# K and Q blocks stacked by common transfers in a four-layer graph network on eight cores

## The diff under test

Q's and K's high and low parts become one tile `kq` with four slots (K high, K low, Q high, Q low), and the two stacked tiles become one. One copy moves a block of K and the matching block of Q, 12 copies of twice the size per pair in place of 24. They begin when Q, K and the V product of the pair are all there; before, Q's 12 went as soon as Q was ready. The factor 1/sqrt(32) is multiplied into Wq and bq once by ScalarE (two more activations) and no longer into the exponential. The row maximum is written with its sign turned at once, so the small VectorE operation behind it (L865) goes, 16 in all; what it added for rows without any neighbour is added once to the bias `bo` by GpSimd. All five order lists are made anew; of them only the beginnings of two are shown.

```diff
--- before.py
+++ after.py
@@ -25,7 +25,7 @@
-STACK = 16 * 2 * 3 * R
+STACK = 16 * 3 * R
...
 ORDER = {
     "SP": """
-        stq.0 stk.0 stq.1 stk.1 stq.2 stk.2 stq.3 stk.3 out.0 out.1 out.2 out.3""",
+        st.0 st.1 st.2 st.3 out.0 out.1 out.2 out.3""",
...
     "PE": """
-        wh_0.0 wh_1.0 wh_0.1 g0a.0 wh_1.1 pt0.0 g0a.1 av0.0 wh_0.2 pt0.1 wh_1.2 x1T.0 av0.1 q.0 g0a.2 k.0 v.0 x1T.1 wh_0.3
-        wh_1.3 pt0.2 q.1 g0a.3 av0.2 v.1 pt0.3 k.1 s0.0 av0.3 s1.0 x1T.2 p0.0 q.2 k.2 o0.0 s0.1 s2.0 x1T.3 p1.0 v.2 p0.1 s1.1
...
+        wh_0.0 wh_1.0 wh_0.1 g0a.0 wh_1.1 pt0.0 g0a.1 av0.0 pt0.1 wh_0.2 wh_1.2 x1T.0 g0a.2 av0.1 q.0 wh_0.3 k.0 wh_1.3 pt0.2
+        v.0 x1T.1 av0.2 g0a.3 q.1 v.1 pt0.3 k.1 s0.0 x1T.2 s1.0 av0.3 q.2 p0.0 k.2 o0.0 x1T.3 s2.0 p1.0 v.2 s0.1 o1.0 p2.0 q.3
...
@@ -175,11 +175,11 @@
         att_out = sb("att_out", [P, 2 * D])
 
         top0, top2, top3 = sb("top0", [P, NG, 4, G]), sb("top2", [P, NG, 4, G, H2]), sb("top3", [P, NG, 4, G])
-        s1max, s1neg, s1sum, s1rec = (sb("s1" + n, [P, NG, 2, R]) for n in ("max", "neg", "sum", "rec"))
+        s1neg, s1sum, s1rec = (sb("s1" + n, [P, NG, 2, R]) for n in ("neg", "sum", "rec"))
         n_bn, n_mv = sb("n_bn", [P, NG, 5, G, 6]), sb("n_mv", [P, NG, 5, G, 2])
         n_ve, n_rs = (sb("n_" + n, [P, NG, 5, G]) for n in ("ve", "rs"))
 
-        UNITS = 15
+        UNITS, QS = 15, 11
 
         def at(i, unit, name, shape, dt=F32):
 
@@ -217,13 +217,15 @@
 
                 g.xt, g.xn = at(i, 0, "xt", halves), at(i, 1, "xn", flat)
                 wide = [P, G, D + 2]
-                g.xT, g.wh, g.kk = both_at(i, 2, "xT", halves), both_at(i, 4, "wh", wide), both_at(i, 6, "kk", halves)
-                g.x1T_, g.qq, g.p0 = both_at(i, 2, "x1T", halves), both_at(i, 4, "qq", halves), both_at(i, 7, "p0", [P, G, P])
+                g.xT, g.wh = both_at(i, 2, "xT", halves), both_at(i, 4, "wh", wide)
+                g.x1T_, g.p0 = both_at(i, 2, "x1T", halves), both_at(i, 7, "p0", [P, G, P])
                 g.val, g.xr = both_at(i, 8, "val", flat), at(i, 10, "xr", flat)
                 g.eT = at(i, 8, "eT", [P, G * P], F32R)
                 g.m0 = g.xt[:, 0].rearrange("p (g n) -> p g n", g=G)
 
-                g.ks, g.qs = (at(i, u, n, [3 * DH, R, C, G * P], F32R) for u, n in ((0, "ks"), (11, "qs")))
+                g.kq, g.stacks = at(i, 4, "kq", [P, 4, C * G * P], F32R), at(i, 0, "stacks", [3 * DH, UNITS, C * G * P], F32R)
+                g.ks, g.qs = (g.stacks[:, u:u + R].rearrange("p r (c n) -> p r c n", c=C) for u in (0, QS))
+                g.kk, g.qq = ([g.kq[:, k].rearrange("p (c n) -> p c n", c=C) for k in pair] for pair in ((0, 1), (2, 3)))
                 g.pT, g.sm, g.onat = both_at(i, 4, "pT", [P, R * P]), at(i, 6, "sm", [P, R, P]), at(i, 7, "onat", flat)
                 g.oT, g.x2n = both_at(i, 11, "oT", halves), at(i, 13, "x2n", flat)
 
@@ -241,7 +243,7 @@
 
                 g.e0, g.e3 = (tuple(t[:, :, D:] for t in pair) for pair in (g.wh, g.wh3))
                 g.top0, g.top2, g.top3 = top0[:, i], top2[:, i], top3[:, i]
-                g.s1max, g.s1neg, g.s1sum, g.s1rec = s1max[:, i], s1neg[:, i], s1sum[:, i], s1rec[:, i]
+                g.s1neg, g.s1sum, g.s1rec = s1neg[:, i], s1sum[:, i], s1rec[:, i]
                 g.bn, g.mv, g.ve, g.rs = n_bn[:, i], n_mv[:, i], n_ve[:, i], n_rs[:, i]
 
             def bank(g, k, *cols):
...
@@ -330,26 +332,20 @@
                 sp.dma_start(g.xt[:].rearrange("p c n -> p (c n)"), x_t[g.i]).then_inc(S[f"x_in{g.i}"], 16)
                 sp.dma_start(g.xn[:], xn_v[g.i]).then_inc(S[f"x_in{g.i}"], 16)
 
-            def stack(name, order):
-
-                def fn(g):
-                    src, to = (g.qq, g.qs) if name == "q" else (g.kk, g.ks)
-                    sp.wait_ge(S[name + "_hi"], g.all)
-                    sp.wait_ge(S[name + "_lo"], g.all)
-                    if name == "q":
-
-                        sp.wait_ge(S["W_lo"], list(SPLIT).index(("Wo", "Wh", "W3", "Wout")[g.i]) + 1)
-                        if g.i in (1, 3):
-                            sp.wait_ge(S["prep"], PREP.index("Wa" if g.i == 1 else "Wout_a") + 1)
-                    else:
-
-                        sp.wait_ge(S["v_ps"], g.all)
-                        sp.wait_ge(S["xr"], g.all)
-                    for j, which in enumerate(order):
-                        for r in range(R):
-                            sp.dma_start(f(to[DH * j:DH * (j + 1), r]), f(src[which][DH * r:DH * (r + 1)])) \
-                              .then_inc(S[f"stack{g.i}"], 16)
-                return fn
+            def stack(g):
+
+                for name in ("q_hi", "q_lo", "k_hi", "k_lo"):
+                    sp.wait_ge(S[name], g.all)
+                sp.wait_ge(S["W_lo"], list(SPLIT).index(("Wo", "Wh", "W3", "Wout")[g.i]) + 1)
+                if g.i in (1, 3):
+                    sp.wait_ge(S["prep"], PREP.index("Wa" if g.i == 1 else "Wout_a") + 1)
+
+                sp.wait_ge(S["v_ps"], g.all)
+                sp.wait_ge(S["xr"], g.all)
+                for j, which in enumerate((slice(0, 3, 2), slice(1, 3), slice(0, 4, 3))):
+                    for r in range(R):
+                        sp.dma_start(f(g.stacks[DH * j:DH * (j + 1), r:r + QS + 1:QS]), f(g.kq[DH * r:DH * (r + 1), which])) \
+                          .then_inc(S[f"stack{g.i}"], 16)
 
             def store(g):
                 sp.wait_ge(S["x4"], g.all)
@@ -372,7 +368,7 @@
             weights_in("Wout")
             load(turns[3])
             weights_in("W3")
-            rounds("SP", {"stq": stack("q", (0, 0, 1)), "stk": stack("k", (0, 1, 0)), "out": store})
+            rounds("SP", {"st": stack, "out": store})
             sp.wait_ge(S["out"], 16 * NG)
 
 
@@ -415,6 +411,10 @@
             def x1_plus(g):
                 pool.wait_ge(S["x1"], g.all)
                 pool.wait_ge(S["rows_in"], 16)
+                if g.first:
+                    pool.wait_ge(S["prep"], PREP.index("masks") + 1)
+                    nc.gpsimd.tensor_tensor(rowsb[:, 0], rowsb[:, 0], valid[:, 2:3].to_broadcast([P, D]), ALU.add).then_inc(S["bo"], 1)
+                    pool.wait_ge(S["bo"], 1)
                 nc.gpsimd.tensor_tensor(g.xr[:], g.xn[:], row["bo"], ALU.add).then_inc(S["xr"], 1)
 
             def n1(g):
@@ -480,6 +480,11 @@
                 def fn(g):
                     act.wait_ge(S[SPLIT[name] + "_in"], 16)
                     hi, _, src = main(name)
+                    if name == "Wq":
+                        act.wait_ge(S["cols_in"], 16)
+                        nc.scalar.activation(colsb[:, BQ], colsb[:, BQ], ACT.Identity, scale=SCALE).then_inc(S["Wq_scaled"], 1)
+                        nc.scalar.activation(src, src, ACT.Identity, scale=SCALE).then_inc(S["Wq_scaled"], 1)
+                        act.wait_ge(S["Wq_scaled"], 2)
                     nc.scalar.activation(hi, src, ACT.Identity).then_inc(S["W_hi"], 1)
                 return fn
 
@@ -548,13 +553,13 @@
 
             def probs(u):
                 def fn(g):
-                    act.wait_ge(S["sneg"], g.nth(f"s{u}"))
+                    act.wait_ge(S["smax"], g.nth(f"s{u}"))
 
                     if u:
                         act.wait_ge(S["p1_ps"], g.nth(f"p{u - 1}"))
                     for r in range(R):
                         last = nc.scalar.activation(g.sm[:, r], g.bank(u % 2, slice(r * P, (r + 1) * P)), ACT.Exp, bias=g.s1neg[:, u % 2, r:r + 1],
-                                             scale=SCALE, accum_out=g.s1sum[:, u % 2, r:r + 1])
+                                             accum_out=g.s1sum[:, u % 2, r:r + 1])
                     last.then_inc(S["s_p"], 1)
                 return fn
 
@@ -859,10 +864,8 @@
                 def fn(g):
                     w = u % 2
                     dve.wait_ge(S["s_ps"], g.nth(f"s{u}"))
-                    V.tensor_reduce(g.s1max[:, w], g.bank(w).rearrange("p (r n) -> p r n", r=R), AX, ALU.max) \
+                    V.tensor_reduce(g.s1neg[:, w], g.bank(w).rearrange("p (r n) -> p r n", r=R), AX, ALU.max, negate=True) \
                      .then_inc(S["smax"], 1)
-                    dve.wait_ge(S["smax"], g.nth(f"s{u}"))
-                    V.tensor_scalar(g.s1neg[:, w], g.s1max[:, w], -SCALE, valid[:, 2:3], ALU.mult, ALU.add).then_inc(S["sneg"], 1)
                 return fn
 
             def sums(u):
```

More of the change, by code:

```diff
@@ L54 @@
     "SP": """
-        stq.0 stk.0 stq.1 stk.1 stq.2 stk.2 stq.3 stk.3 out.0 out.1 out.2 out.3""",
+        st.0 st.1 st.2 st.3 out.0 out.1 out.2 out.3""",
     "POOL": """
-        x0.0 Wq.0 x0.1 Wk.0 Wv.0 Wo.0 x0.2 n0.0 xr.0 Wh.0 n0.1 x0.3 Wout.0 n0.2 xr.1 xr.2 w1.0 w2.0 n0.3 W3.0 xr.3 n1.0 x2.0
-        n1.1 x2.1 xb.0 xb.1 g2c0.0 g2c1.0 g2c0.1 g2c1.1 n1.2 n1.3 hh0.0 hh1.0 x2.2 hh2.0 hh3.0 xb.2 g2c0.2 g2c1.2 hh0.1 g2c0.3
-        hh1.1 g2c1.3 x2.3 xb.3 hh2.1 hh3.1 hh0.2 hh1.2 hh2.2 hh3.2 hh0.3 hh1.3 o3T.0 f1h.0 hh2.3 hh3.3 o3T.1 n2.0 f1h.1 n3.0
@@ L60 @@
```

(50 more changed lines are left out.)

## What the kernel has to compute

```python
q = split_heads(h @ Wq.T + bq)          # 8 heads of 32
k = split_heads(h @ Wk.T + bk)
v = split_heads(h @ Wv.T + bv)
scores = jnp.einsum('bhqd,bhkd->bhqk', q, k) * (1.0 / np.sqrt(32))
scores = jnp.where((adj == 0)[None, None, :, :], -jnp.inf, scores)
attn = jax.nn.softmax(scores, axis=-1)
out = jnp.einsum('bhqk,bhkd->bhqd', attn, v)
return out.transpose(0, 2, 1, 3).reshape(b, n, 256) @ Wo.T + bo
```

## The kernel as it stood

| | |
|---|---|
| time, median of 3 | 256.44 us (254.79 to 256.81) |
| profiled execution, its own time | 257.89 us |
| span of its slowest core (core 3) | 256.0 us |
| TensorE busy | 207.9 us, 81% |
| VectorE busy | 180.6 us, 71% |
| ScalarE busy | 151.6 us, 59% |
| GpSimd busy | 103.9 us, 41% |
| first stacking copy issued | 37.67 us |
| stacking copies | 96 of 64.0 KB, 2.0 us from issue to landing |

### One profiled run, no edit

How to read it: one execution, slowest core, us unless ns; L and a number is a source line. 1 busy time by engine, 2 the same in 40 slices (tenths; PEclk the granted TensorE clock), 3 DMA queues, 4 the chain that set the end, 5 groups by cost and what they waited for, 6 DMA issues and landing times. The chain is left out here.

```text
span 256.0 us, 4360 instructions; the slowest of 8 cores (249.9 to 256.0 us)
## 1 busy us (share of the span) xinstructions
PE 207.9 (81%) x1472; PEld 193.3 (76%) x1472; DVE 180.6 (71%) x524; ACT 151.6 (59%) x446; POOL 103.9 (41%) x111
## 2 busy tenths in 40 slices
PE   0038686957789699899999999999999999886760
PEld 0037585956789598899998999999999999774550
DVE  2463679699677555689679875555464487999895
ACT  2036638444457448179999689999679745632210
POOL 3064592635510000121813266448345636556431
PEclk9999798695799858999999999999999999999796
DMA  6999804434334332300000000000000000000004
GB/s 150 273 334 309 297 35 103 103 92 103 96 92 104 87 89 51 76 0 0 4 0 4 0 4 0 0 3 0 3 0 0 4 1 0 3 0 0 0 1 164
DMA packets 9254, 16.54 MB, mean 65 GB/s; under 512 B 2064, under 2 KB 4368, under 8 KB 8720
## 3 DMA queue, kind: packets, MB, share of 16 engines
q1 hardware_dynamic: 9232, 16.26, 22.3%
HBM read 8.92 MB, written 1.05 MB: 39 GB/s over the span
## 5 line engine op out<-in xcount | busy, mean ns | idle before, releaser
L556 ACT ACTIVATE sm<-ps,s1neg 128x128 f32<-128x128 f32 x64 | 22.9, 388 | 16.6 <-DVE s1neg L865 14.6
L404 POOL TENSOR_TENSOR n_ve<-n_mv,eps_t 128x2 f32<-128x2 f32 x20 | 4.2, 208 | 66.9 <-DVE n_mv L800 66.9
L442 POOL TENSOR_TENSOR hT_lo<-he,hT_hi 128x512 fp32r<-128x512 f32 x16 | 20.6, 1293 | 16.9 <-ACT hT_hi L618 16.9
L267 PE MATMUL ps<-w_lo,xT_hi 128*128 128x258 f32 x16 | 6.3, 392 | 18.6 <-DVEq L736 17.2
L267 PE MATMUL ps<-hT_lo,w_hi 128*128 128x256 f32 x64 | 18.5, 289 | 0.1
L267 PEld LDWEIGHTS ps<-w_lo,xT_hi 128*128 128x128 f32 x16 | 4.3, 267 | 18.8 <-issue 17.2
L267 PE MATMUL ps<-w_lo,hT_hi 128*128 128x258 f32 x64 | 18.4, 287 | 0.0
L945 DVE SCALAR_TENSOR_TENSOR he<-he,ps 128x512 f32<-128x512 f32 x16 | 10.9, 685 | 10.5 <-ACT he L489 10.4
L267 PE MATMUL ps<-val_lo,pT_hi 128*128 128x128 f32 x64 | 18.3, 285 | 0.0
L269 PE MATMUL ps<-val_hi,pT_hi 128*128 128x128 f32 x64 | 18.2, 284 | 0.0
L268 PE MATMUL ps<-val_hi,pT_lo 128*128 128x128 f32 x64 | 18.1, 283 | 0.0
(11 more groups left out here) (240 smaller groups left out, 864.2 us busy)
## 6 DMA issues: line engine op xcount, KB each, us to landing
qs<-qq_hi SPq DMA_DIRECT2D x32, 64.0 KB, 2.0
ks<-kk_hi SPq DMA_DIRECT2D x32, 64.0 KB, 2.0
xt<-in_x_t SPq DMA_DIRECT2D x4, 256.0 KB, 11.2
xn<-in_x_n SPq DMA_DIRECT2D x4, 256.0 KB, 13.7
raw_Wqkvo<-in_weights SPq DMA_DIRECT2D x1, 1024.0 KB, 9.0
att_h<-in_att_rows SPq DMA_DIRECT2D x2, 512.0 KB, 11.9
raw_Wh<-in_weights SPq DMA_DIRECT2D x1, 1024.0 KB, 16.1
raw_Wout<-in_weights SPq DMA_DIRECT2D x1, 1024.0 KB, 19.7
```

Source lines behind the costliest of these rows:

```text
L267: nc.tensor.matmul(dst, a[0], b[1], start=start, stop=False)
L404: nc.gpsimd.tensor_tensor(ve, var, eps_t[:], ALU.add).then_inc(S[n + "_rs"], 1)
L442: nc.gpsimd.tensor_tensor(g.hT[1][:, h], g.he[:, h % 2].rearrange("p (c n) -> p c n", c=C), f(g.hT[0][:, h]), ALU.subtract).then_inc(S["h_ ...
L556: last = nc.scalar.activation(g.sm[:, r], g.bank(u % 2, slice(r * P, (r + 1) * P)), ACT.Exp, bias=g.s1neg[:, u % 2, r:r + 1], scale=SCALE, ...
```

## Forecast, written ahead of the run

The prediction took SyncE's issuing of the stacking copies to set the pace; 5 us from the copies and some 3 us from shorter waits and a denser TensorE took 256.4 to 248.4 us, forecast as 248.5 us, between 242 and 254 us.

## On the chip

The kernel now needs 3.8% less time.

The kernel after takes 247.14 us (median of 4 runs, 245.64 to 259.95), the kernel before beside it 256.16 us. The ratio is 0.962, with a 95% interval of 0.954 to 0.970: 9.0 us less by the medians, 9.8 us by the ratio.

A forecast was written before the change was run, and what follows sets the result against it.

The forecast's parts named there:

- The issue time follows the number of copies, not their size: SyncE's queue: each stacking copy takes 0.61 us to issue whatever its size, so a pair's twelve take about 7.3 us.
- The rival: SyncE's queue: two-block copies issue twice as long, 14.6 us a pair, starting 2.4 us later; near 260 us; slower 0.07.
- Pair 0 is issued 5.1 us earlier, pair 1 3.7 us: SyncE's queue: with K ready at 40.1 and 58.0 us, the pairs are issued at about 47.4 and 65.3 us.
- 5 us from the copies: Stacking copies on SyncE: twelve instead of 24 per pair were counted as 5 us of the 8 us gain.
- 3 us from shorter waits behind the maxima and a denser TensorE at a better clock: Row maxima and TensorE: shorter waits and denser work at a better clock were counted as some 3 us.
- What is done before 107 us reached the end: TensorE: busy 111.83 of 113 us behind 107 us, so work done earlier before then should reach the end nearly whole.
- The scaling of Wq lies in the shadow of the loads: Start of the kernel: scaling Wq and adding to the bias lie ahead of the 38 to 107 us stretch.
- VectorE keeps the gain in bounds: VectorE, 38 to 107 us: busy 51.12 of 69 us, losing little but 16 small operations, it limits gains far beyond that.

## Looking back

### Why the forecast was right in size and wrong in its parts

The forecast was 248.5 us, 8 us faster: 5 us from halving the stacking copies, 3 us from shorter waits behind the row maxima and a denser TensorE. The kernel takes 247.14 us, 0.962 (0.954 to 0.970) of the time before.

**Main cause: the issuing of the copies, together with an order of work that uses the freed queue.** The 24 copies of a pair kept SyncE's queue issuing nearly without a break, and the scores waited for the last one. With 12 copies a pair takes 7.8 to 9.6 us. The copies halved alone gave 250.9 us (ratio 0.980). The new order lists, with the scale in Wq and the one-step maxima (together the folding) but with 24 copies, gave 262.4 us (1.022): there the queue issues from 45.60 to 109.15 us without a gap of more than 0.9 us. Both together give the 9 to 10 us. So neither part has a price of its own: halving the copies is worth 5 to 6 us in the old order and 15 us in the new one.

- *The issue time follows the number of copies, not their size.* Right: one copy of 64 KB took 0.575 us to issue before, one of 128 KB takes 0.597 us (medians). A pair's 12 take 7.8 to 9.6 us where 7.3 us were forecast, since a few single issues took up to 1.96 us; 24 took 14.9 us for pair 0 before. The rival, that a copy of two blocks takes twice as long to issue, is refuted. The Trainium skill, "DMA: Bandwidth & Descriptors", Rules for kernel authors, says to coalesce many small transfers into a large one; the trace agrees, since twice the bytes cost 0.4 us more to land (2.4 against 2.0 us) and 0.02 us more to issue. The Trainium skill, "DMA: Bandwidth & Descriptors", Issuing engines are not separate DMA queues, holds the sequencer's time to start a transfer to be usually small beside the transfer itself. Here it was not small in effect: a copy took 0.575 us to issue and 2.0 us from issue to landing, but several were under way at once while their issues followed one another, and so 24 issues per pair set the pace.
- *Pair 0 is issued 5.1 us earlier, pair 1 3.7 us.* For pair 0 wrong in the kernel after: it is issued by 52.46 us, 0.1 us earlier, since the new order has K's low part ready only at 44.44 us instead of 40.09 us (the first copy goes out at 44.5 to 47.3 us over the eight cores). With the copies halved in the old order it was issued by 46.97 us, as worked out. Pair 1 is as forecast in both, 65.16 and 64.46 us (forecast 65.3). The step that failed took the time at which K is ready from the old order and applied it to the new lists.
- *5 us from the copies.* Right for the copies alone (0.980 of 256.6 us is 5.1 us less), but that is only the part that the old order can use: there the queue then idles 24.0 us for the next pair's K and V, and TensorE from 38 to 107 us waits 1.4 us for copies instead of 5.0 us. In the kernel after the 5 us are not a term of their own, and the pair 0 from which they were worked out is no earlier; that the sum came close is in part luck.
- *3 us from shorter waits behind the maxima and a denser TensorE at a better clock.* Both happened, but the cause is the lists, to which the forecast gave no term, and they were worth about 5 us. ScalarE's wait for the maxima fell from 14.6 to 2.9 us (38 to 130 us). It was still 11.6 us with copies and folding in the old order, and 5.5 us with the copies and the new order without the folding: the lists took most of it. The times say the same. With copies and folding in the old order the kernel took 252.0 us (0.981), no less than with the copies alone; the kernel after with the folding taken out took 246.75 us (0.966), against 246.35 us (0.963) for the kernel after beside it. The folding is thus worth 0.4 to 0.9 us, inside both intervals; the lists make the step from 0.981 to 0.962. From 38 to 107 us TensorE, as a mean over the eight cores, was idle 12.7 us at a granted clock of 0.86 before, 10.9 us at 0.91 with the copies alone, 11.0 us at 0.90 with copies and folding in the old order, and 5.0 us at 0.96 after. What is done before 107 us reached the end, as forecast: TensorE was busy nearly without a gap from there to 220 us before (111.8 of 113 us).
- *The scaling of Wq lies in the shadow of the loads, and VectorE keeps the gain in bounds.* No cost of the scaling shows in the times (0.963 with it, 0.966 without). VectorE rose from 51.1 to 58.4 of the 69 us, and the gain did not stop at the 8 us forecast; how near it is to a bound no run shows.

Not foreseen was a loss inside the gain: at 29 us the new order runs GpSimd's 4.50 us subtraction of Wh beside two scalings on VectorE, and these take 5.02 us together instead of 0.73 us. With that subtraction moved behind another sum the scalings took 0.73 us, but TensorE then waited 2.64 us for GpSimd elsewhere, and the kernel took 246.2 us (0.960), the same within the intervals.

What stays open is which entries of the lists bring the 5 us: but for the one GpSimd entry they were exchanged as a whole. The new lists without both the folding and the common copies were not tried.

### What to carry to other kernels

Where many small copies feed a stage, read the queue's timeline: if it issues without gaps, count copies, not bytes, and merge them even if the merged copy must start later. Then look at what the queue waits for next, because an order of work laid out for the slow queue keeps back part of the gain; here the old order gave 5 to 6 us and the new one 9 to 10 us. A new order fitted to the merged copies can be a loss without them (262.4 us against 256.6 us), so forecast the two together and give the order a term of its own. Take the time at which an input is ready from the new order, not from the old one: here K of the first pair came some 4 us later.

### What the runs showed of the hardware

A VectorE scaling with its tensors in SBUF did not advance while GpSimd subtracted two SBUF tensors: beside a GpSimd operation of 4.50 us one of two such scalings took 4.69 us and the other 0.40 us, and without it the two took 0.73 us together. On core 3 of the same execution a scaling of only two elements per partition took 4.26 us beside GpSimd's 4.51 us, where on core 0 it took 0.23 us just ahead of it. A VectorE subtraction that reads one operand from PSUM kept its 0.69 us beside the same GpSimd operation in the kernel before (33.31 us, GpSimd from 32.70 to 37.27 us). The Trainium skill, "SBUF — State Buffer", Who interferes with whom, says that tensor_scalar can enter a mode that needs the port pair shared with GpSimd, and that the one that issues second then blocks fully until the other is done. The trace agrees on the full block: the held scaling ended 0.15 us behind GpSimd's operation on core 0 and 0.03 us behind it on core 3. On core 3 it also started second (30.64 against 30.36 us); on core 0 its row starts 0.05 us ahead of GpSimd's (28.64 against 28.69 us), so the rows there do not show which was first.

The granted clock of TensorE from 38 to 107 us, a mean of its two levels, was 0.80 to 0.93 on the eight cores of the kernel before, 0.85 to 0.95 with the copies alone and 0.94 to 0.98 in the kernel after; from 107 to 220 us it was 0.98 to 1.00 in all of them. From kernel to kernel it rose as TensorE's idle time there fell (12.7, 10.9 and 5.0 us as means over the cores). From core to core of one kernel it did not: before, a core with 14.1 us idle had 0.93 and one with 9.8 us had 0.82. So no run here shows that fewer waits alone raise the clock. From before to after 6.2 us of idle time went from this stretch on the profiled cores, and 112 more products (489 against 377) were run in it, with 23 fewer done from 16 to 38 us (80 against 103). At the 0.151 us of busy time that a product took before, 6.2 us would hold 41; the rest goes with the higher clock, and the mix of products in the stretch was not compared.
